# Matrix loads shared by two issuing engines, and staging done four units ahead, in the last pass of a four-layer graph network

### What does this kernel compute?

```python
h = relu(layernorm(x)); x = x + relu(concat(h, adj @ h) @ W0.T + b0)
h = relu(layernorm(x)); x = x + normalised_rows(D (adj + I) D h @ W1.T + b1)
h = relu(layernorm(x)); x = x + gru(relu((adj @ h) @ Wm.T + bm), h)
h = relu(layernorm(x))
z  = leaky_relu(d * (adj @ (d * h)) @ Wa + ba, 0.1)          # d = 1/sqrt(row sums)
S  = exp(-sqrt(max(|zi|^2 + |zj|^2 - 2 z z.T, 0) + 1e-10) / 2)
S  = S kept only at the 4 largest of each row                 # the search
A2 = S + adj;  d2 = 1/sqrt(row sums of A2)
x  = x + d2 * (A2 @ (d2 * h)) @ Wb + bb                       # the last pass
```

### What does the change do?

After the search, every second load is issued by ACT, at the head of the visit that follows the one which frees its slot. ACT's staging of a split unit moves four visits ahead of PE's use. The weighing of the neighbours is planned a little later (first at 10 instead of 8 us, then every 5.4 instead of 5.2 us). The unit that stood behind tile 30's scores now stands behind tile 31's, and one subtraction on DVE (`last_rest(m - 1)`) moves behind the last index search.

```diff
-LAST_US, NEAR_US, NEAR_FIRST = 1.7, 5.2, 8.0
+LAST_US, NEAR_US, NEAR_FIRST = 1.7, 5.4, 10.0
...
-            self.beside.setdefault(min(8 + c // 3 * 4 + c % 3, NT - 1), []).append(v)
+            at = 8 + c // 3 * 4 + c % 3
+            self.beside.setdefault(at if at < NT - 2 else NT - 1, []).append(v)
...
+SENT_BY_ACT = range(PLAN.search_end - 1 + SLOTS, len(PLAN.visits), 2)
+UPPER_AHEAD = 4
...
             for v in PLAN.visits[SLOTS:]:
-                load_unit(v)
+                if v.n not in SENT_BY_ACT:
+                    load_unit(v)
...
+            def load_unit(v):
+
+                s = v.n % SLOTS
+                act.wait_ge(used, v.n - SLOTS + 1)
+                nc.scalar.dma_start(ring[:, s, :, :], at_in[v.b, v.u, :, :, :]).then_inc(at_loaded[s], 16)
...
             for v in PLAN.visits[PLAN.search_end:]:
-                if v.split:
-                    upper(v)
+                if v.n - 1 + SLOTS in SENT_BY_ACT:
+                    load_unit(PLAN.visits[v.n - 1 + SLOTS])
+                if v.n + UPPER_AHEAD < len(PLAN.visits) and PLAN.visits[v.n + UPPER_AHEAD].split:
+                    upper(PLAN.visits[v.n + UPPER_AHEAD])
...
             scan_places(NT - 2)
-            last_rest(m - 1)
             new_degrees(m)
             scan_places(NT - 1)
             new_inverse(m)
+            last_rest(m - 1)
             last_rest(m)
```

### What did one profiled run look like?

How to read it: one execution, slowest core, us unless ns; L and a number is a source line. 1 busy time by engine, 2 the same in 40 slices (tenths; PEclk the granted TensorE clock), 3 DMA queues, 4 the chain that set the end, 5 groups by cost and what they waited for, 6 DMA issues and landing times.

```text
span 1444.2 us, 15176 instructions
## 1 busy us (share of the span) xinstructions
PE 1348.8 (93%) x5366; PEld 952.5 (66%) x5366; DVE 1077.6 (75%) x1494; ACT 710.5 (49%) x1084; POOL 135.3 (9%) x146
## 2 busy tenths in 40 slices
PE   7999999999999999999998999989999999567987
PEld 4556677787788767777777777767777764123443
DVE  8987888889998977766658995999999992122223
ACT  2312333347765777655556775566666652022223
POOL 0000000000000000000000000000000004747360
PEclk9999999999999999999999999999999999669999
DMA  9777665558675865656558898001111129266995
GB/s 341 242 259 238 217 208 199 189 185 320 241 243 207 293 229 191 213 196 203 182 178 307 281 333 306 0 8 51 52 51 51 51 91 328 84 238 211 348 320 186
DMA packets 82858, 291.46 MB, mean 202 GB/s; under 512 B 10848, under 2 KB 10976, under 8 KB 82784
## 3 DMA queue, kind: packets, MB, share of 16 engines
q1 hardware_dynamic: 78048, 280.01, 55.8%
q0 software_dynamic: 4736, 10.49, 2.4%
HBM read 286.27 MB, written 4.19 MB: 201 GB/s over the span
## 4 chain that ended last, share of the span: by engine, by line
PE 61%; DVE 27%; issue 4%; another core or an unknown queue 3%; ACT 2%; POOL 1%; DMA 1%; SPq 0%; ACTq 0%; POOLq 0%
PE ps L449 17%; PE ps L444 12%; PE ps L446 11%; PE ps L445 11%; DVE best_at L1158 9%; DVE rows_T L1154 8%; DVE A_lo L1082 5%; POOL landing L1274 1%; PE ps L519 1%; PE ps L547 1%; PE ps L482 1%; PE ps L548 1%; PE ps L488 1%; DVE hn L938 1%
## 5 line engine op out<-in xcount | busy, mean ns | idle before, releaser
L1082 DVE TENSOR_TENSOR A_lo<-ring,A_hi 128x1024 fp32r<-128x1024 f32 x335 | 397.9, 1217 | 142.2 <-ACT A_hi L659 112.7
L659 ACT ACTIVATE A_hi<-ring 128x1024 fp32r<-128x1024 f32 x335 | 345.6, 1056 | 136.9 <-PE ps L446 92.9
L449 PE MATMUL ps<-ring,G_last 128*128 128x512 f32 x468 | 220.0, 614 | 35.7 <-issue 35.7
L444 PE MATMUL ps<-A_hi,G_odd_hi 128*128 128x512 f32 x534 | 217.5, 407 | 11.0 <-DVE A_lo L1082 10.6
L446 PE MATMUL ps<-A_hi,G_odd_lo 128*128 128x512 f32 x534 | 209.9, 393 | 0.0
L445 PE MATMUL ps<-A_lo,G_odd_hi 128*128 128x512 f32 x534 | 209.4, 392 | 0.0
L449 PEld LDWEIGHTS ps<-ring,G_last 128*128 128x128 f32 x468 | 91.0, 196 | 145.8 <-issue 143.8
L659 ACT ACTIVATE scores<-ps,neg_sq 128x1024 f32<-128x1024 f32 x128 | 137.6, 1111 | 52.7 <-PE ps L620 30.4
L444 PE MATMUL ps<-A_hi,G_even_hi 128*128 128x512 f32 x368 | 153.6, 417 | 0.2 <-DVE A_lo L1082 0.2
L1154 DVE MAX8 rows_T<-scores 128x8 f32<-128x4096 f32 x32 | 141.3, 4415 | 9.0 <-ACT scores L659 9.0
L446 PE MATMUL ps<-A_hi,G_even_lo 128*128 128x512 f32 x368 | 143.6, 390 | 0.0
(11 more groups left out here) (134 smaller groups left out, 1417.4 us busy)
## 6 DMA issues: line engine op xcount, KB each, us to landing
ring<-adj_t SPq DMA_DIRECT2D x524, 512.0 KB
X<-x_rows SPq DMA_DIRECT2D x8, 256.0 KB, 7.2
scaled_rows<-G_last POOLq DMA_DIRECT2D x8, 256.0 KB, 2.7
landing<-scaled_rows,best_at POOLq DMA_INDIRECT x128
out_rows<-X SPq DMA_DIRECT2D x8, 256.0 KB, 4.7
pack<-packed SPq DMA_DIRECT2D x1, 836.0 KB, 14.8
pack<-packed SPq DMA_DIRECT2D x1, 192.0 KB, 3.8
```

The source lines that it names most:

```text
L444: mm(acc, G_hi[odd][:, kb, t, :], hi, start=start, stop=False)
L449: done = mm(acc, G[:, kb, t, :], ring[:, s, k, :], start=start, stop=stop)
L659: return nc.scalar.activation(out_ap, in_ap, func, **k)
L1082: v_.tensor_tensor(A_lo[:, s, :, :], ring[:, s, :, :], A_hi[:, slot_of(v), :, :].bitcast(fp32), ALU.subtract).then_inc(lower_ready, 1)
```

### What were the times without the change?

| | us |
|---|---|
| median of 3 runs | 1442.45 |
| profiled execution, its own time | 1446.02 |
| its span in the profile | 1444.2 |
| PE busy | 1348.8 (93%) |
| DVE busy | 1077.6 (75%) |
| ACT busy | 710.5 (49%) |
| POOL busy | 135.3 (9%) |

### Faster or slower?

New time over old: 0.996, so close to no change.

The changed kernel took 1439.75 us (median of 42 runs, 1434.49 to 1443.15), the kernel before 1445.22 us beside it (42 runs, 1436.67 to 1454.07): a ratio of 0.996, 95% interval 0.9948 to 0.9971. That is 5.5 us or 0.4% faster, within 1%. The profiled execution took 1440.01 us.

A forecast was written before the change was run, and what follows sets the result against it. The prediction took PE to bound the last pass and summed 1442.5 - 12.4 (staging) - 10 (crawls) + 2.4 (two more tiles at the end) = 1422.5 us. It forecast 1422 us, between 1394 and 1448.

The forecast's parts named there:

- PE bounds the last pass: Last pass, from about 1200 us: PE sets the pace at 1.72 us a visit, and loads keep up at that pace.
- Staging split units on ACT four visits ahead: Last pass: removes PE's waits of 4.73 us before the visit at 1283 us and 7.7 us from 1378.2 us, about -12 us.
- The crawls: PE slows while POOL gathers, costing about 37 us from 1236 and 14 from 1323 us; a fifth saved, -10 us.
- A second queue: Last pass: a second queue of loads may refill the ring faster; no separate size, counted within the crawls' -10 us.
- Two tiles more behind the last visit: End of the kernel: tiles 28 and 29 are also scaled on ACT behind the last visit, +2.4 us.
- The moved unit: Behind the search: with the moved subtraction, changes PE's total by nothing and only starts the gathers under 2 us sooner.
- faster by over 1%: Whole kernel: the outcome given the highest chance, 0.55, against 0.27 for within 1%.
- the rival: Last pass: POOL hardly pauses, a crawl like the first returns, 37 us lost, 1467 us; slower by over 1% had 0.18.

### Why was the prediction wrong?

Main cause of the measured outcome: the gain of 5.5 us (1445.22 to 1439.75 us) is that POOL's first unbroken run of gathers ends sooner, after 40 gathers instead of 52. While this run lasts PE is held up, and it lost 30.1 instead of 40.1 us there (the gaps of over 0.7 us between the starts of its matmuls in the last pass, each less the usual 0.43 us). That the gathers hold PE up is shown by leaving three of four out: PE lost 0.8 us instead of 60.8 and the kernel took 1383.54 us. That it takes an unbroken run is shown by letting POOL pause after every eight: no load left over 0.2 us late. Across the kernels, runs of 40 or 44 gathers went with 26.5 to 31.3 us lost in this first hold-up, runs of 48 or 52 with 34.9 to 40.1. The second hold-up, 14.2 us, is gone too; but stops at split units of 19.7 us where 4.6 stood, and an end longer by 2.4 us, give most of this back.

No single part of the change carries the gain, and the parts do not add up. The later weighing alone took the kernel before from 1445.25 to 1440.62 us (ratio 0.9968, 0.9949 to 0.9987), about the whole gain; but with the weighing as before and all else changed the kernel took 1434.45 us against 1447.23, so in the changed kernel the later weighing costs time. Staging four visits ahead alone took 1452.8 us against 1448.39, the loads from ACT alone 1454.28 against 1447.23. The changed kernel without the moved unit and subtraction took 1440.61 us (ratio 0.9956 to the kernel before, as good as with them).

Point by point:

- **PE bounds the last pass, and loads keep up when PE runs.** Right. With one gather a tile instead of four, PE lost 0.8 us there and the kernel took 1383.54 us.
- **Staging split units on ACT four visits ahead removes 4.7 and 7.7 us of PE's waits: -12.** This is the step that failed, in its size and in its cause. The size was misread: PE waited for staged units 9.3 us in the whole last pass of the kernel before, and of the 7.7 us at 1378 us PE spent the first part on matmuls and waited 3.66 us. In the kernel before, ACT at 1280 us, PE around 1380 us, and PE's first matmuls of split units over the last pass:
```profile
1280.06 0.60 ACT L659 ACTIVATE rows_T<-ps 128x512 f32<-128x512 f32 x1 [43.76 <-remote]
...
1370.06 12.18 PE L449 MATMUL ps<-ring,G_last 128*128 128x512 f32 x28
1385.90 0.47 PE L444 MATMUL ps<-A_hi,G_odd_hi 128*128 128x512 f32 x1 [3.66 <-DVE A_lo L1082]
...
L444 PE MATMUL ps<-A_hi,G_odd_hi 128*128 128x512 f32 x22 | 12.8, 580 | 9.7 <-DVE A_lo L1082 9.3 <-issue 0.4
```
  The cause was another too: PE's wait for the split unit at 1283 us was the end of the first hold-up, not a stage put too late in ACT's order. ACT's eviction ahead of it had stood 43.8 us for PE's own signal. The staging alone was 4 us slower. In the changed kernel PE waits longer for staged units than before (18.9 against 10.6 us over the whole execution), in stops of 8.9, 5.9 and 4.9 us. One reason is that only ACT's half was moved: DVE's half still stands behind a weighing that waits for ACT's scaling, which waits behind ACT's load for PE's late signal. With DVE's half ahead too the changed kernel took 1433.76 us (ratio 0.9903, 0.9871 to 0.9935); the stop of 8.9 us went, but two of 10.2 and 6.1 us stood elsewhere, so the late signals remain a reason of their own.
- **The crawls (PE starting 4 or 5 matmuls in 10 us while POOL gathers) shrink by a fifth of 51 us, as ACT is tied to PE and weighs later: -10.** Right in direction, too small in size: the first went from 40.1 to 30.1 us and the second, 14.2 us, is gone, together 24.2 us. In exchange the stops at split units grew from 4.6 to 19.7 us, one of them near where the second crawl was. The first crawl shrinks because POOL runs dry sooner (last gather before its long pause at 1253.4 instead of 1271.6 us). But the two ways to it, later weighing and ACT's loads, do the same thing and don't add up: with either one taken out of the changed kernel the loss in the first stretch stayed small, at 28.0 us without the later weighing and 26.5 without ACT's loads, and the kernel was faster, at 1434.45 and 1433.96 us (ratio 0.9921 both).
- **A second queue may refill the ring faster.** Wrong, and no cost was put against it. The loads were never short of a queue; they were issued late. The Trainium skill, "DMA: Bandwidth & Descriptors", section "Issuing engines are not separate DMA queues", says that starting DMAs from several engines only saves the time a sequencer takes to start them. The traces agree: an issue takes 0.33 us, and the changed kernel with all loads from SP was 5.8 us faster. What the second queue costs is ACT's time in waiting for PE's signal: alone it brought nine stops of 3.1 to 4.4 us at split units, and in the changed kernel it held the eviction that PE waited for, for 27.93 us. A full stop is not its doing alone: with the later weighing alone and every load from SP, PE stood still for 20.2 us in the first hold-up.
- **Two tiles more behind the last visit: +2.4.** Right: 10.1 us from the last matmul to the end instead of 7.7.
- **The moved unit changes nothing.** Right: the changed kernel without it took 1440.61 us, with it 1439.75.

The sum of 1422.5 us was 20 us under the kernel before; the traces moved by 6.0: PE's loss went from 60.8 to 52.1 us and 2.4 came on at the end. The forecast of -12 from the staging is the miss: where it was to take 12 us off the stops at split units, these grew by 15.1, which ate up most of what the crawls gave. The measured time lies in the range given (1394 to 1448 us), but the likelier outcome named, faster by over 1%, did not come, nor did the rival, another long crawl with 1467 us. That the time lies in the range is partly luck: one term was too large and of the wrong sign, another too small.

Open: why the staging ahead and the later weighing together (with all loads from SP and the moved unit, 0.9921) gain more than the two alone (1.0029 and 0.9968) is not settled. The intervals of 0.996 and 0.9921 just touch, so the costs of ACT's loads and of the later weighing within the changed kernel are less sure than that of ACT's loads alone (1.0058, 1.0034 to 1.0081). That a shorter run of gathers makes a shorter hold-up is read from the kernels side by side; no experiment shortened the first run from 52 to 40 gathers and left all else as it was.

### What carries over to other kernels?

A wait on an engine that is idle long before it ends (here ACT for 43.8 us, put down to "remote") is not mended by asking for its work sooner: look first whether the signal it waits for is late. Put no wait for the bottleneck's progress into an in-order engine that also does work for the bottleneck, such as a load that waits for a free slot; leave loads on an engine that has nothing else to do. Staging that passes through two engines has to be moved ahead on both (here 1433.76 us instead of 1439.75). Two measures that shorten the same stretch are to be priced once. And a stretch on the chain of waits is not yet idle time of the bottleneck: look at what the bottleneck did in it.

### What did the runs show of the hardware that was not expected?

- Indirect gathers of 128 rows, issued by POOL every 1.25 us without a break, delay what waits for PE: loads that leave 0.03 us after PE's end otherwise left up to 47.2 us after it in the kernel before. In the kernel before the first late load left 16.9 us after the first gather; the delay ended 7 us after POOL's last gather of that run (1272.6 and 1279.9 us); then the waiting loads left 0.4 to 0.5 us apart. In the first crawl most of PE's matmul records started 2.1 to 2.8 us apart, at a granted clock of 0.50, which is 1.2 GHz, where they start 0.43 us apart at 2.4 GHz.
- It needs the run, not the number: with POOL pausing up to 5.8 us after every second tile, that is after eight gathers, and as many gathers as before, no load left over 0.2 us late; with a quarter of the gathers, none either.
- What inside the chip holds PE back is open. The Trainium skill, "NOTIFIC — the notification-queue block", section "Interfaces", says that this block's backpressure on what feeds it, when an internal FIFO fills, can stall an engine; no run here shows that this is what happens.
- Gathers of 128 rows of 512 B land late: POOL, waiting right after the issue of the last of a tile's four, waited up to 5.8 us, 60.5 us in 15 waits.
